# Third graph layer: another tile of the maxima on VectorE, and the first head's projection made in the tail

### Which function is being tuned?

```python
def _gat_head(h, node_adj, edge_adj, W, a):
    hW = h @ W
    hp = (node_adj > 0).astype(hW.dtype) @ hW
    hm = (node_adj < 0).astype(hW.dtype) @ hW
    e_plus = leaky_relu(concatenate([hp, hm], axis=1) @ a, ALPHA)[:, 0]
    e_minus = leaky_relu(concatenate([hm, hp], axis=1) @ a, ALPHA)[:, 0]
    att = where(edge_adj > 0, e_plus[None, :], NEG_INF)
    att = where(edge_adj < 0, e_minus[None, :], att)
    att = softmax(att, axis=1)
    return att * edge_adj @ hW
```

### Which lines change?

In the loop VectorE reads tile (1, 1) straight from PSUM in place of tile (2, 1), after its maxima of (0, 0) and (0, 1) and before those of (1, 0), (2, 0) and (2, 1). hW is allocated ahead of the maxima, and two of the three `t` tiles lie in its memory. The projection of head 0 moves from the start of `layer3_attend` to the tail of `layer3_maxima`: TensorE issues it behind the transposes of R and ahead of those of the rows, into banks of `rt` whose head VectorE has already reduced, and ScalarE copies each chunk out.

```diff
--- before.py
+++ after.py
@@ -1737,8 +1737,9 @@
             layer3_front(k, w, h, hT, dg, mk, e2, masks)
         rows = k.sb(ctx, "l3_rows", [P, N], BF16)
         sel = k.sb(ctx, "l3_sel", [P, H3 * P], BF16)
-        layer3_maxima(k, e2, rows, sel, masks)
-        layer3_attend(k, w, hT, e2, rows, sel, masks)
+        hW = k.sb(ctx, "l3_hW", [P, NB, D])
+        layer3_maxima(k, e2, rows, sel, masks, w["L3_gat_W"], hT, hW)
+        layer3_attend(k, w, hT, e2, rows, sel, masks, hW)
         with ExitStack() as c1:
             esT = k.sb(c1, "l3_esT", [P, N])
             layer3_turn(k, esT)
@@ -2040,12 +2041,14 @@
                         argument(c)
 
 
-def layer3_maxima(k, e2, rows, sel, masks):
+def layer3_maxima(k, e2, rows, sel, masks, wk, hT, hW):
 
     with ExitStack() as ctx:
         TR, BR, NR3, DR = 3, 2, 3, 4
         R = k.sb(ctx, "l3_R", [P, H3, N], BF16)
-        t = k.sb(ctx, "l3_t", [P, TR, N], BF16)
+        t_own = k.sb(ctx, "l3_t", [P, N], BF16)
+        t_beneath = hW[:, :, :].rearrange("p b f -> p (b f)").bitcast(BF16).rearrange("p (n i) -> p n i", n=2)
+        t = (t_beneath[:, 0, :], t_beneath[:, 1, :], t_own[:, :])
         neg = k.sb(ctx, "l3_neg", [P, NR3, N], BF16)
         BT = k.sb(ctx, "l3_BT", [P, BR, N], BF16)
         dI = k.sb(ctx, "l3_dI", [P, DR, H3, P], BF16)
@@ -2056,10 +2059,11 @@
         selr = k.sb(ctx, "l3_selr", [H3, H3 * P])
         s_sel, s_db, s_dI, s_sum, s_t, s_m, s_d, s_tr, s_rows, s_rt = (
             k.sem("l3m_" + n) for n in ("sel", "steps", "diagonals", "summed", "logits", "compared", "compared_direct", "turned", "rows", "rows_turned"))
+        s_red, s_hp, s_hw = (k.sem("l3m_" + n) for n in ("reduced", "hW_product", "hW"))
         s_bt = [k.sem("l3m_mask%d" % n) for n in range(BR)]
         s_ng = [k.sem("l3m_neg%d" % n) for n in range(NR3)]
         ORDER = [(h, u) for h in range(H3) for u in range(2)]
-        TO_VECTOR = ((2, 1),)
+        TO_VECTOR = ((1, 1),)
         NV, NA = len(TO_VECTOR), len(ORDER) - len(TO_VECTOR)
         TO_SCALAR = [hu for hu in ORDER if hu not in TO_VECTOR]
 
@@ -2137,7 +2141,7 @@
                             act.wait_ge(s_m, n - TR + 1)
                         for half in range(2):
                             act.wait_ge(s_sum, summed(p, h, u, half))
-                            out = (R[:, h, :] if first else t[:, n % TR, :])[:, ds(half * HALF, HALF)]
+                            out = (R[:, h, :] if first else t[n % TR])[:, ds(half * HALF, HALF)]
                             act.activation(out, masked[:, u, half, :, :].rearrange("p q c -> p (q c)"), ACT.Identity, bias=e2[:, 2 * p + u, 0, h:h + 1]).then_inc(s_t, 1)
 
             @block.vector
@@ -2168,28 +2172,44 @@
                     v.wait_ge(*taken(p, h, u, 1))
                     if n:
                         v.wait_ge(s_m, n)
-                    if p and NV:
-                        v.wait_ge(s_d, 2 * NV * p)
-                    v.tensor_tensor(R[:, h, :], R[:, h, :], t[:, n % TR, :], ALU.max).then_inc(s_m, 1)
+                    if h == 1 and u == 0:
+                        v.wait_ge(s_d, 2 * (p + 1))
+                    v.tensor_tensor(R[:, h, :], R[:, h, :], t[n % TR], ALU.max).then_inc(s_m, 1)
 
                 def direct(p, h, u):
                     for half in range(2):
                         v.wait_ge(s_sum, summed(p, h, u, half))
-                        v.wait_ge(*taken(p, h, 0, half))
-                        if compares_to(p, h, 0):
-                            v.wait_ge(s_m, compares_to(p, h, 0) + (1 if p else 0))
+                        if p == 0:
+                            v.wait_ge(*taken(p, h, 0, half))
+                        elif p == 1:
+                            v.wait_ge(s_d, half + 1)
+                        else:
+                            v.wait_ge(s_m, compares_to(p - 1, h, 0) + 1)
                         r = R[:, h, ds(half * HALF, HALF)]
                         v.scalar_tensor_tensor(r, masked[:, u, half, :, :].rearrange("p q c -> p (q c)"), e2[:, 2 * p + u, 0, h:h + 1], r, ALU.add, ALU.max).then_inc(s_d, 1)
 
                 for p in range(NB // 2):
-                    for h, u in ORDER:
-                        (direct if (h, u) in TO_VECTOR else compare)(p, h, u)
+                    compare(p, 0, 0)
+                    compare(p, 0, 1)
+                    direct(p, 1, 1)
+                    compare(p, 1, 0)
+                    compare(p, 2, 0)
+                    compare(p, 2, 1)
                 v.wait_ge(s_m, compares_to(NB // 2, 0, 0))
                 v.wait_ge(s_d, NV * NB)
 
         with k.block() as block, ExitStack() as pctx:
             rt = k.ps(pctx, "l3_rt", [P, H3, N], BF16)
             ro = k.ps(pctx, "l3_ro", [P, N], BF16)
+
+            def proj(c):
+                return rt[:, c // 2, ds(c % 2 * 2 * CH, 2 * CH)].bitcast(F32).rearrange("p (b f) -> p b f", f=D)
+
+            @block.scalar
+            def _(act):
+                for c in range(NC):
+                    act.wait_ge(s_hp, c + 1)
+                    act.activation(hW[:, 4 * c:4 * c + 4, :], proj(c), ACT.Copy).then_inc(s_hw, 1)
 
             @block.vector
             def _(v):
@@ -2198,6 +2218,7 @@
                 for h in range(H3):
                     v.wait_ge(s_tr, h + 1)
                     step(v.tensor_reduce(mx[:, h, :], rt[:, h, :].rearrange("p (b q) -> p b q", q=P), AX_X, ALU.max))
+                    v.sem_inc(s_red, 1)
                 mf = mx[:, :, :].rearrange("p h b -> p (h b)")
                 step(v.scalar_tensor_tensor(mf, mf, -0.5 * BIG, mf, ALU.is_gt, ALU.mult))
                 step(v.tensor_scalar(rn[:, :, 0:H3].rearrange("p b h -> p h b"), mx[:, :, :], -1.0, None, ALU.mult))
@@ -2211,18 +2232,22 @@
                     for b in range(NB):
                         mm = pe.transpose(rt[:, h, ds(b * P, P)], R[:, h, ds(b * P, P)], k.ident_b[:, :])
                     mm.then_inc(s_tr, 1)
+                for c in range(NC):
+                    pe.wait_ge(s_red, c // 2 + 1)
+                    for b in range(4):
+                        mm = pe.matmul(proj(c)[:, b, :], hT[:, ds((4 * c + b) * P, P)], wk[:, 0, :], start=True, stop=True)
+                    mm.then_inc(s_hp, 1)
                 pe.wait_ge(s_rows, 1)
                 for b in range(NB):
                     pe.transpose(ro[:, ds(b * P, P)], rn[:, b, :], k.ident_b[:, :]).then_inc(s_rt, 1)
 
 
-def layer3_attend(k, w, hT, e2, rows, sel, masks):
+def layer3_attend(k, w, hT, e2, rows, sel, masks, hW):
 
 
     with ExitStack() as ctx:
         GROUPS = 2 * H3
         MR, UR = 3, 3
-        hW = k.sb(ctx, "l3_hW", [P, NB, D])
         M = k.sb(ctx, "l3_M", [P, N], BF16)
         mk = k.sb(ctx, "l3_mk", [P, MR, 2, HALF], BF16)
         U = k.sb(ctx, "l3_U", [P, UR, HALF])
@@ -2266,7 +2291,7 @@
 
                 def project(h, c):
                     if c:
-                        pe.wait_ge(s_hw, 4 * h + c)
+                        pe.wait_ge(s_hw, 4 * (h - 1) + c)
                     else:
                         pe.wait_ge(s_m, 4 * h + 2)
                     for b in range(4):
@@ -2277,7 +2302,7 @@
                     if c % 2:
                         pe.wait_ge(s_m, 4 * h + c)
                     elif h == 0 and c:
-                        pe.wait_ge(s_hw, 4)
+                        pe.wait_ge(s_m, 2)
                     elif h:
                         pe.wait_ge(s_es, 4 * (2 * h - 1 + c // 2))
                     pe.matmul(tbf, sel[:, ds(h * P, P)], rows[:, ds(c * CH, CH)], start=True, stop=True).then_inc(s_mp, 1)
@@ -2295,8 +2320,8 @@
                     pe.wait_ge(s_w, g + 1)
                     if jb == 0:
                         pe.wait_ge(s_ak, g // NB)
-                    if jb % 4 == 0 and half == 0:
-                        pe.wait_ge(s_hw, 4 * h + jb // 4 + 1)
+                    if jb % 4 == 0 and half == 0 and h:
+                        pe.wait_ge(s_hw, 4 * (h - 1) + jb // 4 + 1)
                     for q in range(2):
                         mm = pe.matmul(acc[:, q, :], hW[:, jb, :], W[:, g % 2, ds(q * CH, CH)], start=jb == 0, stop=jb == NB - 1, skip_group_check=True)
                     mm.then_inc(s_pv, 1)
@@ -2318,7 +2343,7 @@
                     if n == GROUPS - 1:
                         pe.wait_ge(s_es, 4 * n)
                     elif n % 2:
-                        pe.wait_ge(s_hw, 4 * ((n + 1) // 2 + 1))
+                        pe.wait_ge(s_hw, 4 * ((n + 1) // 2))
                     else:
                         pe.wait_ge(s_m, 4 * (n // 2 + 1))
                     for b in range(4):
@@ -2339,8 +2364,6 @@
                         pe.matmul(ps[:, n, q, :], k.zeros[:, 0:P], k.zeros[:, :], start=True, stop=False, skip_group_check=True).then_inc(s_const, 1)
                 for c in range(2):
                     spread(0, c)
-                for c in range(4):
-                    project(0, c)
                 mask(0)
                 for g in range(GROUPS * NB):
```

(7 more changed lines are left out.)

### What does the profiler show before the change?

One profiled execution on the slowest core, in us unless ns is written; L12 is line 12 of the kernel. 1 busy time (PEld: TensorE's weight loads), 2 busy tenths in 40 slices (PEclk: granted clock), 3 DMA queues, 4 the chain that ended last, 5 costly groups with the idle time before them and its releaser, 6 DMA issues. The chain is left out here.

```text
span 1865.2 us, 19898 instructions
## 1 busy us (share of the span) xinstructions
PE 1510.0 (81%) x6700; PEld 612.1 (33%) x6700; DVE 1435.1 (77%) x1659; ACT 1222.3 (66%) x1424; POOL 214.8 (12%) x112
## 2 busy tenths in 40 slices
PE   6998877876678886588888888848977679999996
PEld 4664323332232223222222222225532133333333
DVE  5235379999749999799999999966756757788874
ACT  6665666664469996499999999952128724444432
POOL 0000058877200000000000000020001100000000
PEclk9999989999889998799999999976989979999998
DMA  9105422222222220345454445413446335555541
GB/s 342 46 1 205 181 68 72 66 69 74 75 82 90 91 91 23 137 149 171 173 173 166 151 171 171 147 49 139 164 164 203 102 112 170 160 170 169 170 133 46
DMA packets 84668, 239.24 MB, mean 128 GB/s; under 512 B 10627, under 2 KB 16910, under 8 KB 80718
## 3 DMA queue, kind: packets, MB, share of 16 engines
q1 hardware_dynamic: 84566, 237.96, 38.2%
HBM read 201.03 MB, written 36.90 MB: 128 GB/s over the span
## 5 line engine op out<-in xcount | busy, mean ns | idle before, releaser
L2390 ACT ACTIVATE l_U<-l_ps,l_e 128x1024 f32<-128x1024 f32 x96 | 106.8, 1113 | 136.9 <-PE l_ps L2290 136.9
L2301 PE MATMUL l_acc<-l_W,l_hW 128*128 128x512 f32 x384 | 186.0, 607 | 12.5 <-DVE l_W L2441 6.0
L1519 ACT ACTIVATE l_ps<-l_X,l_ad,l_per_head 128x1024 f32<-128x1024 f32 x160 | 192.3, 1203 | 4.7 <-DVE l_X L1555 4.7
L1308 ACT ACTIVATE l_t<-l_masked,l_ad 128x1024 bf16<-128x1024 f32 x180 | 181.1, 1259 | 0.0
L1530 ACT ACTIVATE l_E<-l_ps 128x1024 f32<-128x1024 f32 x160 | 163.3, 1021 | 14.2 <-PE l_ps L1474 13.0
L979 DVE TENSOR_TENSOR_SCAN l_hs<-l_dA,l_state,l_dBu 128x512 f32<-128x512 f32 x128 | 156.8, 1266 | 16.4 <-POOL l_dBu L719 7.5
L2441 DVE TENSOR_TENSOR l_W<-l_U,adjT 128x1024 f32<-128x1024 f32 x96 | 117.4, 1223 | 60.6 <-ACT l_U L2390 60.1
L719 POOL TENSOR_TENSOR l_dBu<-adjT,l_bc 128x1024 f32<-128x1024 f32 x64 | 150.5, 2358 | 53.1 <-DVE l_hs L979 38.3
L1485 PE MATMUL l_acc<-l_E,l_V 128*32 128x512 f32 x1024 | 136.4, 604 | 23.4 <-DVE l_sums L1569 9.9
L1474 PE MATMUL l_ps<-l_BT,ident_b 128*128 128x512 bf16 x512 | 152.9, 380 | 0.0
L1471 PE MATMUL l_ps<-l_rows,ident_b 128*128 128x512 bf16 x320 | 97.7, 387 | 48.5 <-ACT l_ps L1519 37.4
(11 more groups left out here) (370 smaller groups left out, 2665.0 us busy)
## 6 DMA issues: line engine op xcount, KB each, us to landing
l_BT<-adj_masks SPq DMA_DIRECT2D x128, 512.0 KB, 3.3
l_mk<-l_masks SPq DMA_DIRECT2D x96, 512.0 KB, 3.6
adjT<-in_adjT SPq DMA_DIRECT2D x16, 1024.0 KB, 5.7
l_bc<-l_b_rows SPq DMA_DIRECT2D x64, 256.0 KB, 3.2
l_masks<-l_mk SPq DMA_DIRECT2D x32, 512.0 KB, 3.7
adj_bf<-l_adj_b SPq DMA_DIRECT2D x32, 256.0 KB, 2.0
adj_masks<-l_mask SPq DMA_DIRECT2D x16, 512.0 KB, 2.9
l_BT<-l_masks SPq DMA_DIRECT2D x16, 512.0 KB, 4.0
```

What stands on the lines that cost most here:

```text
L1308: act.activation(out, masked[:, h % 2, half, :, :].rearrange("p q c -> p (q c)"), ACT.Identity, bias=ad[:, jb, h:h + 1]).then_inc(s_t, 1)
L1519: act.activation(ps[:, g % PR, :, :].rearrange("p q c -> p (q c)"), X[:, g % XR, :], ACT.Prelu, bias=ad[:, jb, h:h + 1], scale=of_heads["e ...
L2301: mm = pe.matmul(acc[:, q, :], hW[:, jb, :], W[:, g % 2, ds(q * CH, CH)], start=jb == 0, stop=jb == NB - 1, skip_group_check=True)
```

### How long did it take before?

| what | value |
|---|---|
| median of three runs | 1869.15 us (1867.75 to 1869.92) |
| the profiled execution's own time | 1867.01 us |
| span of its profile | 1865.2 us |
| busy: TensorE, VectorE, ScalarE, GpSimd | 1510.0, 1435.1, 1222.3, 214.8 us |
| granted TensorE clock, mean | 0.946 |
| first and last read of PSUM by ScalarE in the maxima loop (L2141) | 1390.9 and 1484.9 us |
| one such read, 128x1024, x80 | 1.115 us (median) |
| one VectorE maximum from SBUF (L2173), 128x2048, x37 | 1.226 us |
| one VectorE read straight from PSUM (L2182), 128x1024, x16 | 1.278 us |
| transposes of R in the tail (L2212), and the first exponential (L2390) | start at 1490.58 and 1519.62 us |

### What was predicted before the run?

ScalarE was taken to set the maxima loop's pace, with idle gaps in each pair. The loop's 15 us plus 7 us from hand-over and tail make 22 us: 1869.2 - 22 = 1847 us, between 1842 and 1854.

### Faster or slower?

The edit saved 1.3% of the run time.

The kernel after took 1845.09 us (median of four runs, 1841.11 to 1847.15) where the kernel before took 1868.49 us (1867.75 to 1869.92): 23.4 us less, ratio 0.9873, 95% interval 0.9858 to 0.9888. Its profiled execution took 1841.11 us and is its fastest. The layer that changes is the fourth, numbered 3 from zero; it is not the third.

The account below looks back on a forecast made before the run.

Parts of the forecast that it names:

- VectorE reads its own tile straight from PSUM too late: Maxima loop: VectorE's direct read of (2, 1) starts late, TensorE refills only behind it, and ScalarE idles 1.56 us per pair.
- the loop's 15 us: Maxima loop: seven pairs at 1.8 us less, plus about 2 us in the first pair and at the end.
- seven pairs at 1.8 us less: Maxima loop: each of seven pairs falls from 12.15 us to 10.2 to 10.4 us.
- about 2 us more for the first pair and the end: Maxima loop: the first pair and the end together gain about 2 us.
- four projection chunks, 8.9 us: Hand-over: without the chunks and their copies the first exponential begins near 1510.7, not 1519.62, gaining 8.9 us.
- the price of the chunks in their new place: Tail: chunks take 8.3 us at clock 0.50 against 5.43 us TensorE idle; rows up to 2.9 us later, 2 us taken.
- the hand-over and the tail together: Hand-over gain of 8.9 us less the tail's price of 2 us: 7 us left.
- strongest way to a slower end: Loop: VectorE's (0, 1), (1, 1) delay the refill, ScalarE waits over 2.2 us per pair; tail gives back its part; slower 0.02.
- The 1876 us: Whole kernel: time named for the slower end, with refill delayed in each pair and the tail's part given back.

### Why was the prediction right, and where steps of it missed?

The main cause is the maxima loop: 14.9 of the 23.4 us. The prediction said that ScalarE sets its pace but waits 1.56 and 0.18 us in each pair of blocks, because VectorE reads its own tile straight from PSUM too late and TensorE can refill that PSUM group only behind it. That mechanism is shown. The loop shortened from 99.7 to 84.7 us, ScalarE read without a gap in its middle, and a pair fell from 12.15 to 10.05 us. With the loop's edit alone the kernel took 1854.1 us, 14.4 us less than before.

Why the read was late is shown as well. With the last head's tile still on VectorE, but read ahead of VectorE's maximum of tile (2, 0) (head 2, first block of the pair), a pair lasted 10.34 us, the loop was 11.5 us shorter, and the kernel took 1855.2 us, 13.3 us less than before. So most of the loss lay in VectorE's order, where the direct read stood behind a maximum that itself waits for ScalarE's last tile of the pair. With the middle head's tile the remaining gap of 0.18 us goes as well, which brings a pair from 10.34 to 10.05 us.

That the loop's 15 us came out so closely is partly luck, since two terms of it were mis-sized and offset each other. The prediction took seven pairs at 1.8 us less (10.2 to 10.4 us each) and about 2 us more for the first pair and the end. Only the five pairs in the middle gained fully, 2.1 us each and 10.6 us together: ten reads start every 1.005 us, and the 8.28 us for eight from which 10.3 us was worked out counts the whole last record, which runs past the point where the next read could start. The first two pairs gained 0.4 us together, and the last pair with the end of the loop gained 4.0 us.

Of the hand-over, from VectorE's copy of the rows to the first exponential, the prediction said that the exponential would no longer wait for four projection chunks, 8.9 us. It is now 8.5 us and not 17.4, 9.0 us less. With the projection's move alone the kernel took 1861.01 us, 7.5 us less than before (5.4 to 12.5 us by the interval of its ratio); by the medians the two parts alone give 21.9 us, against 23.4 us measured with both.

The step that missed most is the price of the chunks in their new place: "the rows come up to 2.9 us later; I take 2 us". It was worked out from the old clock, 8.3 us for four chunks at 0.50. The rows did not come later but 1.0 us earlier (10.6 us into the tail and not 11.6). The projection ran at 1.00 in 4.06 us, between the transposes of R and the end of VectorE's reductions, and the clock stayed up for the row transposes: 1.07 us, not 1.89. When the projection stood behind the row transposes and not ahead of them, TensorE idled 4.96 us, the transposes ran at 0.50, the first exponential came 5.2 us later in the trace, and the kernel took 1850.97 us, 5.9 us more than with the projection ahead. The Trainium skill ("TensorE: Matmul & The Clock Gate", "What's actually happening") says that the clock is set by how busy TensorE has lately been; for the row transposes the trace agrees.

Something else was not forecast at all and offsets this. In the profiled execution the attention stage starts with TensorE at 0.50 for its first 5 us, not 0.87: the first four weighted-sum matmuls take 3.45 us, not 1.98, and the time from the first exponential to the first copy of the sums grows from 49.7 to 51.0 us. After that the two kernels keep the same pace to 0.1 us. The six traces order this time by the clock at the start of the stage:

| kernel | granted clock, first 10 us of exponentials | first exponential to first copy of the sums |
|---|---|---|
| before | 0.94 | 49.7 us |
| loop's edit alone | 0.94 | 49.7 us |
| both parts | 0.73 | 51.0 us |
| VectorE's order alone | 0.69 | 51.4 us |
| both, projection behind the row transposes | 0.66 | 52.1 us |
| projection's move alone | 0.60 | 52.2 us |

So the clock there accounts for the 1.3 us. What set that clock stays open. It is not just that no projection runs right ahead of the stage: with VectorE's order alone changed the projection runs there as before, and the clock was 0.50 in the first 5 us all the same. The 1.3 us are therefore not shown to be a price of the move. The tail, 3 us better than forecast, and this loss, 1.3 us, leave the hand-over and the tail together at 8.7 us where 7 us were predicted, and the sum at 23.4 us where 22 us were.

The chain that the prediction named as its strongest way to a slower end, a refill held up by VectorE's maximum of (0, 1) and its direct read of (1, 1), came close and did no harm: the refill of the second half ended at 1439.74, and ScalarE read it at about 1440.2. The 1876 us named for that case follow from no sum: a wait of 2.2 us in a pair of 10.3 us gives 12.5 us, 0.35 us more than before, which is about 3 us in eight pairs, or about 1872 us with nothing gained behind the loop.

### What carries over to other kernels?

When an engine that sets the pace has a short gap once per round, follow the buffer it waits for back to its last reader, and look at what stands ahead of that reader in its own queue: moving one read ahead of one maximum was worth 1.8 us in each steady round of 12.15 us and 11.5 us over the loop, with no work taken away. Count the steady rounds, and size the first and the last from their own rows: here the first two gained almost nothing and the last one most. Work that only waits to be done can go into the idle time of its engine in an earlier stage, where it also keeps TensorE's clock up; price it at the clock that it will find there. The clock at the start of the stage that it leaves can differ with the same code there (0.87, 0.89 and 0.50 in three kernels here), so compare several traces before giving a microsecond to the change.

### What did the runs show of the hardware?

- TensorE's clock reached 1.00 by the end of 48 transposes (4.47 us; mean granted clock 0.60 from their start to that of the projection), before any other matmul had run in that stage and behind 3.94 us of idle time, and held through the next 4.06 us of projection.
- The same attention stage behind the same projection (11.2 to 11.3 us at 0.50) began at a granted clock of 0.87 and 0.89 in two kernels and at 0.50 in a third, over its first 5 us. Only the loop ahead of both differed.
- ScalarE's records in the loop grew from a median of 1.115 us to 1.251 us in the kernel after and with the loop's edit alone (1.131 us with VectorE's order alone), while they still start every 1.005 us. The length of a record is not what an instruction costs here. The Trainium skill ("ScalarE: Activation LUTs", "What ACT_TABLE_LOAD costs") puts such a read at about 280 ns and 0.833 ns an element, with 93 ns of overlap between neighbours. That makes an estimate of 1.04 us from start to start; the trace has 1.005 us and decides.
